# Graph attention on one core: x transposed by VectorE from exchanged 32x32 blocks, row maxima turned by VectorE, ten S^T tiles masked on TensorE

**Trace summary.** One profiled execution on the slowest core, in us unless ns is written; L12 is line 12 of the kernel. 1 busy time (PEld: TensorE's weight loads), 2 busy tenths in 40 slices (PEclk: granted clock), 3 DMA queues, 4 the chain that ended last, 5 costly groups with the idle time before them and its releaser, 6 DMA issues.

```text
span 722.0 us, 12642 instructions
## 1 busy us (share of the span) xinstructions
PE 694.8 (96%) x3736; PEld 411.0 (57%) x3736; DVE 575.9 (80%) x1498; ACT 581.6 (81%) x1137; POOL 517.4 (72%) x416
## 2 busy tenths in 40 slices
PE   7899999999999999999999999999999999999994
PEld 6655656556655655665565566556556655645442
DVE  4687788888888888888888888888887887878764
ACT  4059888989798888989888898988979798888852
POOL 4007986868798687879868787886878788687600
PEclk9999999999999999999999999999999999999998
DMA  8777565566748555674855768475566757445201
GB/s 237 157 175 176 140 118 143 155 121 170 173 97 212 124 151 130 163 170 107 198 133 152 133 158 168 115 197 128 152 140 148 175 118 193 112 119 90 73 16 59
DMA packets 98947, 102.80 MB, mean 142 GB/s; under 512 B 40000, under 2 KB 66112, under 8 KB 98880
## 3 DMA queue, kind: packets, MB, share of 16 engines
q1 hardware_dynamic: 97792, 100.95, 58.8%
q10 hardware_dynamic: 1088, 1.05, 0.4%
HBM read 34.60 MB, written 8.39 MB: 60 GB/s over the span
## 4 chain that ended last, share of the span: by engine, by line
PE 82%; DVE 8%; issue 4%; ACT 3%; DMA 2%; SPq 0%; POOLq 0%; POOL 0%; DVEq 0%; ACTq 0%
PE ps_st L509 18%; PE ps_pv L525 16%; PE ps_s L490 15%; PE ps_short L565 10%; PE ps_short L606 8%; PE ps_short L578 6%; DVE ps_s L760 5%; PE ps_short L544 4%; PE ps_st L513 3%; PE ps_short L554 2%; ACT probs_t L664 1%; DVE lo_q L774 1%; ACT ps_st L676 1%; DMA k_pack<-lo_k 1%; DMA probs_t<-in_wk 1%
## 5 line engine op out<-in xcount | busy, mean ns | idle before, releaser
L760 DVE CUSTOM_DVE_ANT_0 ps_s<-ps_s,mask 128x512 f32<-128x512 f32 x512 | 351.6, 698 | 96.2 <-PE ps_s L490 94.2
L664 ACT ACTIVATE probs_t<-ps_st 128x512 f32<-128x512 f32 x512 | 301.9, 597 | 92.6 <-PE ps_st L509 74.3
L897 POOL TENSOR_TENSOR probs_sum<-probs_sum,probs_t 128x512 f32<-128x512 f32 x240 | 305.5, 1303 | 17.8 <-ACT probs_t L664 13.4
L490 PE MATMUL ps_s<-k_pack,q_pack 96*128 96x512 f32 x512 | 226.5, 442 | 4.4 <-DMA k_pack<-lo_k 2.3
L509 PE MATMUL ps_st<-q_pack,k_pack 97*128 97x512 f32 x512 | 225.5, 444 | 2.2 <-ACT ps_st L676 1.8
L676 ACT CAST ps_st<-mask_t 128x512 f32<-128x512 bf16 x368 | 219.1, 596 | 3.3 <-DMA mask_t<-mask 0.9
L897 POOL TENSOR_TENSOR probs_sum<-probs_t 128x512 f32<-128x512 f32 x120 | 150.1, 1280 | 84.9 <-ACT probs_t L664 84.9
L509 PEld LDWEIGHTS ps_st<-q_pack,k_pack 97*128 97x128 f32 x512 | 96.4, 189 | 116.2 <-ACT ps_st L676 85.4
L525 PE MATMUL ps_pv<-probs_t,v_sb 128*32 128x512 f32 x1024 | 132.9, 602 | 0.0
L490 PEld LDWEIGHTS ps_s<-k_pack,q_pack 96*128 96x128 f32 x512 | 99.0, 193 | 20.5 <-DVE row_max L760 6.0
L903 POOL TENSOR_TENSOR rstd<-var_eps,minus_half 128x4 f32<-128x4 f32 x16 | 16.3, 1017 | 85.4 <-DVE var_eps L839 85.4
(11 more groups left out here) (108 smaller groups left out, 758.1 us busy)
## 6 DMA issues: line engine op xcount, KB each, us to landing
adj_in<-in_adj SPq DMA_DIRECT2D x32, 512.0 KB, 3.7
q_pack<-hi_q SPq DMA_DIRECT2D x64, 256.0 KB, 4.2
k_pack<-hi_k SPq DMA_DIRECT2D x64, 256.0 KB, 5.4
q_pack<-lo_q SPq DMA_DIRECT2D x32, 256.0 KB, 4.0
k_pack<-lo_k SPq DMA_DIRECT2D x32, 256.0 KB, 5.9
x_in<-in_x SPq DMA_DIRECT2D x30, 256.0 KB, 3.0
y<-in_x SPq DMA_DIRECT2D x15, 512.0 KB, 4.0
out<-y SPq DMA_DIRECT2D x15, 512.0 KB, 3.2
```

The lines of the kernel that those rows point to most:

```text
L490: pe.matmul(ps_s[n % 2][:, :], q_pack[b.parity][0:ROWS, g * HG + i, t * P:(t + 1) * P], k_pack[b.parity][0:ROWS, g * HG + i, :], start=Tru ...
L664: act.activation(probs_t[:, slot_of(g, t), i, :], ps_st[n % ST_BANKS][:, :], ACT.Exp, scale=SCALE).then_inc(probs_ready, 1)
L760: dve.tensor_tensor_reduce(ps_s[n % 2][:, :], ps_s[n % 2][:, :], mask[b.parity][:, t, :], 1.0, -3.0e38, ALU.add, ALU.max, row_max[b.parity ...
L897: ins = pool.tensor_tensor(probs_sum[g][:, i, :], so_far[:, i, :], probs_t[:, slot_of(g, t), i, :], ALU.add)
```

**Old kernel.**

| | before |
|---|---|
| time, median of 3 runs | 723.82 us (722.69 to 724.67) |
| profiled execution, its time | 723.77 us |
| profiled execution, its span | 722.0 us |
| TensorE matmul busy | 694.8 us (96%) |
| VectorE busy | 575.9 us (80%) |
| ScalarE busy | 581.6 us (81%) |
| GpSimd busy | 517.4 us (72%) |
| main DMA queue, share of 16 engines | 58.8% |

**Reference program.**

```python
x: (16, 512, 256) f32     adj: (16, 512, 512) i32     Wq, Wk, Wv, Wo: (256, 256) f32
q, k, v = heads(x @ Wq), heads(x @ Wk), heads(x @ Wv)          # 8 heads of 32
scores = einsum('bhnd,bhmd->bhnm', q, k) / sqrt(32)
scores = where(adj.astype(bool), scores, -inf)
attn = softmax(scores, axis=-1)
out = relu(einsum('bhnm,bhmd->bhnd', attn, v)) @ Wo
result = layernorm(x + out)                                     # eps 1e-5, no scale or shift
```

**Change tried.** From batch 2 on, x is no longer transposed on TensorE. SyncE loads it with exchanged 32x32 blocks: partition c\*32+j of `x_in` gets columns c\*32 to c\*32+31 of row j of each group of 32 rows, in pieces of 128 bytes, four transfers for each half of the columns. VectorE then transposes every 32x32 block within its place, two instructions a batch (`turn_x`), and writes the result into the PSUM bank that TensorE wrote before. Batches 0 and 1 stay on TensorE.

The row maxima are kept in a 128x32 tile for each group of four heads, which VectorE transposes in 32x32 blocks (`turn_max`); four transfers instead of one put them into the packed operand. TensorE's transpose and ScalarE's negating copy are gone; the row of ones in `k_pack` becomes minus ones.

Ten S^T tiles a batch instead of eight get their mask on TensorE, at other places, so ScalarE makes 22 seeds a batch instead of 24. All tables get new positions; those of the steady periods are shown.

```diff
-SEEDED = (0, 1, 2, 3, 4, 5)
+UNSEEDED = (2, 6, 7, 9, 11, 13, 22, 23, 30, 31)
...
-SYNC_JOBS = [("max", 1, 0), ("x", 1, 2), ("pack", 1, 1), ("turn", 0, 1), ("turn", 1, 1), ("turn", 2, 1),
-             ("turn", 3, 1), ("x", 0, 3), ("adj", 1, 2), ("max", 0, 1), ("pack", 0, 2), ("store", 0, -1),
-             ("adj", 0, 3), ("residual", 0, 0)]
+SYNC_JOBS = [("max", 1, 0), ("pack", 1, 1), ("turn", 0, 1), ("x", 0, 3), ("turn", 1, 1), ("x", 1, 3), ("turn", 2, 1),
+             ("turn", 3, 1), ("pack", 0, 2), ("max", 0, 1), ("adj", 1, 2), ("store", 0, -1), ("adj", 0, 3),
+             ("residual", 0, 0)]
...
-EXTRA = [(0, "den", 1, 0, -1), (0, "pv", 0, 0, 0), (1, "max_t", 1, 0, 0), (1, "x_t", 0, 0, 2), (3, "pv", 0, 1, 0),
-         (4, "out", 0, 0, -1), (7, "out", 0, 1, -1), (8, "out", 1, 0, -1), (8, "out", 1, 1, -1), (8, "x_t", 1, 0, 2),
-         (10, "pv", 0, 2, 0), (10, "pv", 0, 3, 0), (11, "qk", 0, 0, 2), (12, "qk", 0, 1, 2), (13, "qk", 1, 0, 2),
-         (14, "qk", 1, 1, 2), (15, "pv", 1, 0, 0), (17, "den", 0, 0, 0), (17, "max_t", 0, 0, 1), (17, "pv", 1, 1, 0),
-         (19, "v", 0, 0, 1), (20, "v", 0, 1, 1), (22, "v", 1, 0, 1), (23, "v", 1, 1, 1), (24, "pv", 1, 2, 0),
-         (25, "qk", 2, 0, 2), (26, "pv", 1, 3, 0), (27, "qk", 2, 1, 2), (28, "qk", 3, 0, 2), (31, "qk", 3, 1, 2)]
+EXTRA = [(0, "den", 1, 0, -1), (0, "pv", 0, 0, 0), (2, "pv", 0, 1, 0), (3, "x_t", 0, 0, 2), (6, "out", 0, 0, -1),
+         (7, "out", 0, 1, -1), (8, "out", 1, 0, -1), (8, "out", 1, 1, -1), (8, "x_t", 1, 0, 2), (10, "pv", 0, 2, 0),
+         (10, "pv", 0, 3, 0), (11, "qk", 0, 0, 2), (12, "qk", 0, 1, 2), (13, "qk", 1, 0, 2), (14, "qk", 1, 1, 2),
+         (15, "pv", 1, 0, 0), (17, "den", 0, 0, 0), (17, "pv", 1, 1, 0), (18, "v", 0, 0, 1), (20, "v", 0, 1, 1),
+         (23, "v", 1, 0, 1), (23, "qk", 2, 0, 2), (24, "v", 1, 1, 1), (25, "qk", 2, 1, 2), (25, "pv", 1, 2, 0),
+         (27, "pv", 1, 3, 0), (28, "qk", 3, 0, 2), (31, "qk", 3, 1, 2)]
...
-SCALAR_EXTRA = [(-1, "evac", 1, -1), (1, "max_t", 1, 0), (1, "x_t", 0, 2), (9, "x_t", 1, 2), (11, "evac", 0, 0),
-                (12, "qk", 0, 2), (15, "qk", 1, 2), (16, "rows", 0, -1), (17, "max_t", 0, 1), (20, "v", 0, 1),
-                (22, "rows", 1, -1), (23, "rows", 2, -1), (24, "v", 1, 1), (27, "qk", 2, 2), (28, "rows", 3, -1),
-                (31, "qk", 3, 2)]
+SCALAR_EXTRA = [(-1, "evac", 1, -1), (4, "x_t", 0, 2), (9, "x_t", 1, 2), (11, "qk", 0, 2), (12, "evac", 0, 0),
+                (15, "qk", 1, 2), (16, "rows", 0, -1), (20, "v", 0, 1), (23, "rows", 1, -1), (23, "rows", 2, -1),
+                (25, "v", 1, 1), (26, "qk", 2, 2), (28, "rows", 3, -1), (31, "qk", 3, 2)]
...
-GPSIMD_EXTRA = [(-1, "attn", 1, -1), (9, "rstd", 0, -1), (23, "attn", 0, 0)]
+GPSIMD_EXTRA = [(2, "attn", 1, -1), (9, "rstd", 0, -1), (23, "attn", 0, 0)]
...
-VECTOR_EXTRA = [(-1, "turn", 1, -1), (1, "invert", 1, -1), (1, "spread", 1, -1), (2, "x_t", 0, 2), (6, "out", 0, -1),
-                (8, "stats", 0, -1), (9, "out", 1, -1), (9, "x_t", 1, 2), (10, "stats", 1, -1), (12, "mask", 0, 2),
-                (12, "mask", 1, 2), (13, "mean", 0, -1), (13, "qk", 0, 2), (15, "shift", 0, -1), (15, "qk", 1, 2),
+VECTOR_EXTRA = [(-1, "max_t", 1, 0), (0, "turn", 1, -1), (0, "x_turn", 0, 2), (1, "invert", 1, -1),
+                (1, "spread", 1, -1), (4, "x_t", 0, 2), (6, "out", 0, -1), (8, "x_turn", 1, 2), (8, "stats", 0, -1),
+                (9, "out", 1, -1), (9, "x_t", 1, 2), (10, "stats", 1, -1), (12, "mask", 0, 2), (12, "mask", 1, 2),
+                (13, "qk", 0, 2), (13, "mean", 0, -1), (15, "max_t", 0, 1), (15, "shift", 0, -1), (15, "qk", 1, 2),
                 (17, "turn", 0, 0), (17, "invert", 0, 0), (18, "spread", 0, 0), (24, "mask", 2, 2),
-                (25, "mask", 3, 2), (31, "qk", 2, 2), (31, "qk", 3, 2)]
+                (25, "mask", 3, 2), (29, "qk", 2, 2), (31, "qk", 3, 2)]
...
-        x_in = sb("x_in", [P, NT // 2, D], F32)
+        x_in = sb("x_in", [P, NT, D], F32)
...
-        row_max = [sb(f"row_max{p}", [P, G, HG, NT], F32) for p in range(2)]
-        neg_max = [sb(f"neg_max{g}", [HG * NT, P], F32R) for g in range(G)]
+        row_max = [sb(f"row_max{g}", [P, DK], F32R) for g in range(G)]
+        max_t = [sb(f"max_t{g}", [P, DK], F32) for g in range(G)]
...
-            return sum(i % (2 * NT) in SEEDED for i in range(n))
+            return sum(i not in UNSEEDED for i in range(n))
...
+        x_blocks = x.rearrange("b (a j) (k c i) -> b k c j a i", j=DK, c=HG, i=DK)
...
-        def x_in_of(b, half):
-
-            return y[:, 2 - 2 * b.off:4 - 2 * b.off, :] if half == 1 and among_first(b) else x_in[:, :, :]
+        def first_x(b):
+
+            return x_in if b.off == 0 else y
+
+        def in_blocks():
+
+            return x_in[:, :, :].rearrange("p t d -> p (t d)").rearrange("p (k a i) -> p k a i", k=KT, i=DK)
+
+        def x_half(b, u):
+
+            return ps_short[bank_number("x_t", u)][:, :].rearrange("p (k n) -> p k n", k=KT)
...
-                wait_apart(sp, max_copied, b.count(2, g + 1), sp_passed)
-                sp.dma_start(q_pack[b.parity][ROWS:ROWS + 1, g * HG:(g + 1) * HG, :].bitcast(F32),
-                             neg_max[g][:, :].bitcast(F32)).then_inc(max_laid[b.parity][g], 16)
-
-            def load_x(b, half):
-                if half == 0 or not among_first(b):
-                    wait_apart(sp, x_t_ready, b.count(2, half), sp_passed)
-                sp.dma_start(x_in_of(b, half), x_v[b.index, :, 2 * half:2 * half + 2, :]).then_inc(x_loaded[half], 16)
+                wait_apart(sp, max_turned, b.count(2, g + 1), sp_passed)
+                row = q_pack[b.parity][ROWS:ROWS + 1, g * HG:(g + 1) * HG, :].bitcast(F32)
+                for q in range(P // DK):
+                    sp.dma_start(row.rearrange("o h (t q r) -> o q (h t) r", q=P // DK, r=DK)[:, q, :, :],
+                                 max_t[g][q * DK:q * DK + HG * NT, :]).then_inc(max_laid[b.parity][g], 16)
+
+            def load_first_x(b, half):
+
+                rows = slice(2 * half, 2 * half + 2)
+                sp.dma_start(first_x(b)[:, rows, :], x_v[b.index, :, rows, :]).then_inc(first_x_loaded[b.off][half], 16)
+
+            def load_x(b, k):
+                if k == 0:
+                    wait_apart(sp, x_t_ready, b.count(2, 0), sp_passed)
+                for c in range(HG):
+                    sp.dma_start(in_blocks()[c * DK:(c + 1) * DK, k, :, :], x_blocks[b.index, k, c]
+                                 ).then_inc(x_loaded, 16)
...
-                    wait(pe, max_laid[b.parity][g], b.count_of_parity(16, 16))
+                    wait(pe, max_laid[b.parity][g], b.count_of_parity(64, 64))
...
-                pe.wait_ge(x_loaded[u], b.count(16, 16))
+                if not among_first(b):
+                    return
+                pe.wait_ge(first_x_loaded[b.off][u], 16)
                 for k in range(KT):
                     for i in range(2):
                         at = (2 * k + i) * P
-                        mm = pe.transpose(bank[:, at:at + P], x_in_of(b, u)[:, i, k * P:(k + 1) * P], ident[:, :])
+                        mm = pe.transpose(bank[:, at:at + P], first_x(b)[:, 2 * u + i, k * P:(k + 1) * P], ident[:, :])
...
-            def max_transposed(b, g, _, bank):
-                wait(pe, max_done, b.count(TILES, NT * HG * (g + 1)))
-                pe.transpose(bank[0:HG * NT, 0:P], row_max[b.parity][:, g, :, :].rearrange("p h t -> p (h t)"),
-                             ident[:, :]).then_inc(max_t_ready, 1)
...
-            def copy_max(b, g, bank):
-                act.wait_ge(max_t_ready, b.count(2, g + 1))
-                wait(act, max_laid[b.plus(-1).parity][g], b.plus(-1).count_of_parity(16, 16) if b.off else 0)
-                act.mul(neg_max[g][:, :], bank[0:HG * NT, 0:P], -1.0).then_inc(max_copied, 1)
...
-                if n == 0:
-                    wait(dve, max_t_ready, b.count(2, -2))
                 if g == 0 and i == 0:
                     dve.wait_ge(mask_made, b.count(NT, t + 1))
+                if n % (NT * HG) == 0:
+                    wait(dve, max_turned, b.count(2, g - 1))
+                    if b.off == 0:
+                        dve.wait_ge(zeroed_max, G)
                 wait_apart(dve, scores_ready, b.count(TILES, n + 1), dve_passed)
                 dve.tensor_tensor_reduce(ps_s[n % 2][:, :], ps_s[n % 2][:, :], mask[b.parity][:, t, :], 1.0, -3.0e38,
-                                         ALU.add, ALU.max, row_max[b.parity][:, g, i, t:t + 1]
+                                         ALU.add, ALU.max, row_max[g][:, i * NT + t:i * NT + t + 1]
...
+            def turn_max(b, g):
+                if b.off:
+                    dve.wait_ge(max_laid[b.plus(-1).parity][g], b.plus(-1).count_of_parity(64, 64))
+                wait_apart(dve, max_done, b.count(TILES, NT * HG * (g + 1)), dve_passed)
+                dve.transpose(max_t[g][:, :], row_max[g][:, :].bitcast(F32)).then_inc(max_turned, 1)
+
+            def turn_x(b, u):
+
```

(78 more changed lines are left out.)

**After the run.** Change in run time: +0.55%.

| | before | after |
|---|---|---|
| time, median | 723.80 us (722.69 to 724.67) | 727.55 us (725.66 to 729.32) |
| ratio, 95% interval | 1 | 1.0055 (1.0034 to 1.0076) |
| profiled execution: time, span | 723.77, 722.0 us | 725.66, 723.9 us |
| TensorE matmul, VectorE, ScalarE busy | 694.8, 575.9, 581.6 us | 694.8, 585.7, 560.1 us |
| main DMA queue, share of 16 engines | 58.8% | 61.7% |

The change is slower by 0.55%. The profiled execution of after is its fastest, so its trace shows less of the loss than the median.

A forecast was written before the change was run, and what follows sets the result against it. The prediction took TensorE to bound the kernel. About 0.7 us a batch saved, some 10 us over 14 batches, came off 723.8 us, plus or minus waits, for a forecast of 713 us, range 703 to 727.

The forecast's parts named there:

- an estimate of the queue's time for x: DMA queue: x load becomes 4,096 packets a batch, at 27 ns each an estimated 7 us of the queue.
- enough room before the turned mask is needed: DMA queue: the x load, an estimated 7 us a batch, was expected to fit before the turned mask is needed.
- The strongest way to the other side: VectorE's added 1.7 us doesn't hide, maxima come late, TensorE waits: net loss 1 us a batch, about 737 us; slower 0.22.
- about 88%: VectorE's busy share, forecast to rise from 83% on a period of about 42.7 us.
- the 1.7 forecast: VectorE: two 128x512 transposes at 0.71 us each and two small ones add 1.7 us a batch, fitting on average.
- TensorE's net gain: TensorE: transposes removed save 1.1 to 1.2 us, mask matmuls add 0.46; net about 0.7 us a batch, some 10 us.
- a few waits would shorten: ScalarE loses two seeds and two maxima copies a batch; its seeds release S^T tiles, so waits shorten; no size given.
- the microsecond or two that it gave back for VectorE: Only two score banks uncouple VectorE from TensorE, so a microsecond or two of the gain is given back.
- The two more mask matmuls: TensorE: two added mask matmuls at 0.23 us each cost 0.46 us a batch.

**Why the prediction was wrong.**

The kernel was forecast at 713 us, 1.5% faster, and measured 727.55 us, 0.55% slower and just outside the range of 703 to 727.

**The main cause.** SyncE issues all these transfers one after another. The change put those of the row maxima behind the pack (the six transfers of 256 KB that lay out the q and k operands) in SyncE's order, and made four transfers of what had been one. The first S^T tile of each batch then waited 0.91 us for the maxima, 0.01 before. With the old order of these three jobs (second half of adj, maxima, pack) and all else of the change, the kernel took 713.13 us, ratio 0.9861 (0.9836 to 0.9886) to the kernel before; the wait was gone, and the period (from the first S tile of a batch to that of the next) fell from 42.44 to 41.43 us. The two profiled spans differ by 13.2 us, and the eleven periods from batch 3 to batch 14 hold 11.1 of them; the medians differ by 14.4. The new order alone in the kernel before cost nothing (722.78 us beside 722.56). So the loss needs both: the order, and something else of the change. That this is the fourfold transfer of the maxima is read from the traces and not shown by a run: behind the pack, one transfer landed on average 1.0 us before TensorE needed it; of the four, the last was issued 1.9 us behind the first and landed 0.9 us too late. The eight transfers of x, two before, added less: in six of eleven batches SyncE, with x, the turned mask and the first half of the pack ahead, was late for the data of the pack's second half, 0.3 us in the mean of the eleven.

**The step that failed.** The forecast treated the transfers as a question of capacity: an estimate of the queue's time for x, and enough room before the turned mask is needed. It looked at the wrong consumer. The turned mask came in time (from 198 to 540 us nobody waited for it); the maxima, a few KB, issued behind it and behind six transfers of 256 KB, did not. SyncE's own time to issue and the order of its jobs were put at nothing, and so was the step from one transfer of the maxima to four, which SyncE took 3.2 us to issue in the batch shown, from 246.71 to 249.93 us of the trace. In the kernel before it was one of 0.59 us.

The chain can be read from the trace alone. The maxima were ready at 243.53 us. SyncE was through with the first half of the pack at 244.40, had to wait for `lo_k` until 244.66, issued the second half, and came to the maxima at 246.71; the last of them was issued at 248.60 and took 4.49 us to land at 253.09, 0.04 us before TensorE went on. The four have a median of 4.5 us here; the second group's, issued ahead of its pack at 264.90, have 2.5, and the first group's have 2.4 with the old order. The Trainium skill, DMA: Bandwidth & Descriptors, section Queues, rings and completion order, says that SyncE's transfers share one ring on each DMA engine, which takes up descriptors in ring order; the trace agrees, in that transfers of the same 2 KB took 4.5 us behind the pack and 2.4 to 2.5 us ahead of it.

**The strongest way to the other side.** The forecast's rival named late row maxima, which is what happened, but through VectorE's added work, at 737 us. VectorE was not the reason: in the faster kernel with the old order it is busier than in the change, 33.19 of 38 us (87%; the forecast said about 88%, of a period of 42.7 us that was 42.27) beside 31.95, and TensorE does not wait at that tile. The new transposes measured 0.72 and 0.21 us, two of each a batch, 1.85 us beside the 1.7 forecast, and they hide.

**TensorE's net gain.** 0.7 us a batch was forecast from the transposes removed less the masks added; 0.84 was measured once the wait is gone (period 42.27 before, 41.43 with the old order). The nearness is in part luck. By the profile's idle times 0.48 us of the 0.84 is idle time that ended: the kernel before was idle 0.48 us a batch, 0.38 of it until VectorE's `lo_q` let the denominators start, and the kernel with the old order 0.00. The forecast had no such term, only that a few waits would shorten; that leaves about 0.36 for the matmuls. The groups of the denominators' matmuls, before and with the old order (count, busy us, mean ns, idle before):

```profile
L544 PE MATMUL ps_short<-probs_sum,ones 128*32 128x512 f32 x240 | 32.0, 605 | 5.3 <-DVE lo_q L774 5.3
...
L563 PE MATMUL ps_short<-probs_sum,ones 128*32 128x512 f32 x240 | 32.0, 605 | 0.0
```

So 713.13 us with the old order meets the forecast of 713, but not by its sum: 723.8 less 10 is 713.8, and with the microsecond or two that it gave back for VectorE about 715.

**The two more mask matmuls.** Priced at 0.46 us a batch. With eight masks again, and the new order kept, the kernel took 719.57 us instead of 727.55 and the period was 0.49 us shorter; 0.11 of that is a shorter wait for the maxima, so about 0.38 is the matmuls. What was hoped in return, that ScalarE's fewer seeds shorten waits, did not outweigh it. Some 2.5 us of the 8.0 are lost once, at the start. Of these, 1.6 lie ahead of batch 1, where the granted clock was 0.57 of full speed from 44 to 48 us; the kernel before, with eight masks, has 0.66 there too, and the one with ten masks and the old order 1.00, so this is not the price of ten masks. The other 0.9 lies behind it: eight S^T tiles in a row were all seeded by ScalarE, TensorE stood idle up to 0.77 us at a time near 60 us, and its granted clock then showed 0.66 and 0.50 in two stretches of 4 us, with eight masks 1.00 in both. With ten masks and the old order it is 0.86 and 0.71 there. Whether it is the masks' places or their number was not tried.

**x's packets.** The estimate of 7 us of the queue a batch, at 27 ns a packet, was too high: the packets of 128 bytes took 13.7 ns each in the trace after, which makes 3.5 us for 4,096 of them. The main queue's share rose by less, from 58.8% of 722.0 us to 61.7% of 723.9, which is 22 us or 1.6 a batch over 14 batches, as the 512 packets of 1,024 bytes that they replace had taken time too (some 1.7 us a batch at the mean of 52.7 ns for that size). The small pieces still cost something while the chain is late: the same bytes in pieces of 2 KB gave 719.31 us in the new order, with the wait at 0.69 us.

What stays open: where all of the 8.2 us lie that the larger pieces gave back, and whether they, or eight masks, would give anything in the old order; and what part of the change makes the new order harmful, the four transfers of the maxima, as the traces suggest, or another.

**What to carry to other kernels.**

When a change lengthens what an issuing engine has to send (more transfers, each some 0.5 to 0.6 us of issue), walk its job list in order and ask of every transfer behind the new ones when it is needed; the one that suffers may be tiny. A small transfer on the critical path goes ahead of large ones, and when a job moves forward, look at what now stands last. When a chain that was mostly TensorE's shows a quarter of issuing and DMA, as here, undo the order before the arithmetic.

**What the runs showed of the hardware.**

Four 2 KB transfers landed in a median of 4.5 us behind six transfers of 256 KB and in 2.4 to 2.5 us ahead of them; one of 8 KB in 4.9 and 1.9 us. Which transfer stood last decided the time: with adj last instead of the maxima the kernel took 748.87 us, with neither behind the pack 713.13. The granted clock of TensorE fell to its lower level (0.50 of full speed, 1.2 instead of 2.4 GHz) from 64 to 68 us of the change, after a stretch in which TensorE waited for ScalarE's seeds up to 0.77 us at a time; sixteen P times V matmuls, from 64.18 us on, then took 3.64 us instead of 1.92 in the kernel before. With adj last it fell in every third batch or so, each time behind the wait for VectorE, and those periods were 1.6 to 2.7 us longer than the others.
